# Another order of the layers' steps and another set of TensorE fillers in a one-core decoder layer

## The edit

The lane string PICKS is replaced by another interleaving of the same steps (each lane keeps its own order and its count: 608 `s`, 386 `m`, 248 `v`, 180 `d`, 155 `x` and so on), and IDLE goes from 18 entries with 83 fillers to 43 entries with 177. No other line changes.

```diff
 PICKS = (
-    "pppppppppkkpkkpppqkvppqmpkmppmmpmmpmmppppqqmmmqqqmmmmmsssmsmsssmmmsssmvmsmvvvvmqkkppmmvsssmssmssmpssmssm"
...
-    "dcddxxxcwwwwddddddwwwwwdcddxxyxddddddxxxxyyywwyywxxyyyyyy")
+    "pppppppppqkkkpkpppvpqpmmpmmpppmmppmmpppkkqqmmmmmmmmmmssmkkssmssmssmvmsssmvvqqqqvmvppmmvssmsssmsmssmssmss"
...
+    "wccccdxdcwwwwxxdddxdddcxxdddxxddddddwwwyywwyywyyyyyxxwwyy")
...
 IDLE = {
-    ("q", 0, 0, 0, 0): 4, ("k", 0, 0, 0, 0): 5, ("vx", 2): 4, ("s1", 0, 0, 8): 3, ("yT", 0, 3, 0, 0): 3,
-    ("o", 0, 3, 0): 2, ("o", 0, 3, 1): 2, ("xT", 1, 3, 0, 0): 6, ("q", 1, 3, 0, 0): 2, ("xT", 1, 3, 0, 1): 10,
-    ("q", 1, 3, 0, 1): 2, ("mT", 1, 3, 0, 0): 10, ("mT", 1, 3, 1, 0): 5, ("mT", 1, 3, 2, 0): 3,
-    ("mT", 1, 3, 3, 0): 3, ("yT", 1, 3, 0, 1): 3, ("o", 1, 3, 1): 2, ("xT", 2, 3, 0, 1): 14,}
+    ("q", 0, 0, 0, 0): 4, ("k", 0, 0, 0, 0): 5, ("xT", 0, 0, 0, 1): 11, ("s1", 0, 0, 6): 3, ("s1", 0, 0, 8): 2,
+    ("s2", 0, 0, 4, 0): 2, ("s1", 0, 3, 6): 3, ("xs1", 0, 0, 2): 5, ("s2", 1, 1, 6, 1): 2, ("s1", 2, 0, 6): 5,
+    ("mT", 0, 2, 0, 2): 5, ("xs1", 1, 0, 2): 3, ("xs1", 1, 1, 2): 1, ("mT", 1, 1, 1, 2): 3, ("mT", 0, 2, 2, 2): 2,
+    ("xs2", 1, 2, 0, 0): 2, ("mT", 1, 1, 3, 2): 3, ("xT", 2, 1, 0, 0): 2, ("s2", 3, 0, 0, 0): 8, ("s1", 3, 2, 2): 3,
+    ("xs1", 2, 1, 2): 1, ("xs1", 2, 3, 2): 4, ("yN", 3, 3, 2): 2, ("yT", 0, 3, 0, 0): 4, ("o", 0, 3, 0): 4,
+    ("o", 0, 3, 1): 2, ("xT", 1, 3, 0, 0): 6, ("q", 1, 3, 0, 0): 2, ("xT", 1, 3, 0, 1): 12, ("q", 1, 3, 0, 1): 2,
+    ("mT", 1, 3, 0, 0): 11, ("mT", 1, 3, 1, 0): 7, ("xs1", 3, 2, 0): 4, ("mT", 1, 3, 2, 0): 3, ("mT", 1, 3, 3, 0): 2,
+    ("xyN", 3, 0, 0): 1, ("mT", 1, 3, 1, 1): 4, ("xs1", 3, 2, 3): 3, ("xyN", 3, 1, 1): 3, ("xyN", 3, 2, 1): 3,
+    ("xyN", 3, 3, 1): 4, ("o", 1, 3, 1): 2, ("xT", 2, 3, 0, 1): 17,}
```

More of the change, by code:

```diff
@@ L326 @@
-    "sssmdcvsscdmddmxcsscdvvvddqscvssmsssqmdvvcccsdmsmsvvvdmscsssmsddddmdmssccddsmcddvcsssvdccmsmssdmsssdddms"
-    "vsddmmssdddmmddsvdvmmsssdvvvxxxxsxsssxxxxxxvxxssxxxvsssvssvsssvsssscsvvsssvsssvsssvsssvssrxxxxsvsssxsvvv"
-    "vxvxxrxxxyxxyyyyxxxxyyyywwwwcwyycccccwcccccwccwwdcdcwddcdccddddcccwddcddcddccccdddcdddccccdddcdddccccddd"
-    "dcddxxxcwwwwddddddwwwwwdcddxxyxddddddxxxxyyywwyywxxyyyyyy")
+    "pppppppppqkkkpkpppvpqpmmpmmpppmmppmmpppkkqqmmmmmmmmmmssmkkssmssmssmvmsssmvvqqqqvmvppmmvssmsssmsmssmssmss"
@@ new lines @@
+    "mpvsmmvmssmssmsrmssmmqppqvsmmvvmskkssmpsmppmssqqmpvvvmvmmmpmmsssmssvsssmssmvvvsmssmsmssmsvsmsvsmssmvsssm"
+    "mpmmssvsmmsssvsmmsssqvvmmqmsssqmmvvvvmsssvssmssmsssvvqksssmmsvvmsmsssmsrvqmkpsmmpmssmvssmmsssvmssmssvmss"
+    "mssvvmmssqsqmmvvvvsmssmssmsqvssmsspmmvvmssmssmsmvvvssmmssvmsssmsmsvsmssmssmsvsqsmqsmssvvvmmmsssmmpmmvvvs"
+    "mssvsssvssvssqqmvvsssmmpmmpsmmsvvvmxmssmxxmxxxsssxsssvssxsvxkxssmsmsxsvvvssmxxssmsssmxxxxvvvvqmmxqmcqmxm"
+    "msssmssvssmsssqmvsmmvvvvmssccscssccsscsmsvssccccccxmmsxcdcdmdqdmvdvccdmcdddmsmsdmssddddmdmvxdcddccdcdscs"
@@ new lines @@
+    "dccccssmssdsssvmmddcdccdscsdvccddqmddqqmmdvmddddmdmssddmdmddvvmmdmssdssvmxxmxxxxxxxxxssvsssvsssvvsssvssx"
+    "xmxxmxxxssmsxxxsmvvvmsmssmsssmsssmssvmmxsssppppppvvsssppsvvvsssvsspppppppqssqvvspqqsppvvvpmmsssmsmssmssm"
+    "vvmsmssmssmssqqmsmvmsmsssmvmsrmsvmssmssqmvmrvcvvmpmmmvvvssqmsxmsxmssmxxsmxxxmsssxvvsmqmvsmssmssmsmssvsvs"
+    "xmmxxxssvsssvssmssmxsvvvsmssmsxmsqsxmxsqqmxvvvvmmxmmxmsvsssmsmssmsssmvsmmvvvvmsccsscssccscssmvssccmmcxcc"
+    "cxccddvdccdcmmssdddmdmdvdmsmsssdddmddmvdscqddcdccdscsxdcccsmssdsssvmcddcdccmdscsdqcdmdddqmmdvmdcdddmqdms"
@@ new lines @@
+    "sddmdmddsmmdmsdvvvmmxxxxmxxxxxxxxxxxsssvsssvvssmsxssvsssxxsvxsxxvsmmssvvvmsmssmsssmsssmssxpvmmsssvsvvspp"
+    "ppsvvssspppvssspppppsppsqqqvvspppppmmssmvvvmmqsssmsvmmsssmsmssmssmqsmvmmvmsmsssmsmsssmvmssmsvvmqmsmmmrvv"
+    "vmsmssvscmsssvsvqqmvvmssmxmxmsssmsmsvvvsrssmqmvmssmxsmxsmssxssxxxsvsssmmsqvsmssvvmmsxsmssmvvvvsmssmssvss"
+    "sxqmxxssxvvssmxxxxqqmmxsmmxmmssvvmsvsmssmcvsmsmsssmsvvscssccscsscsvsscmmscscxcccxqccddmddmsvdmmsmmdddmdv"
+    "vdvcvcccsscsqmssdsssvssmddmddvvdqmddccddcsmsdvvvcmsscccssccsmssxcsmssddcdddvccssmmssdvdmddmsdmsvdssmsdds"
@@ L331 @@
+    "mdddmsmsddsmmdddvvmmsssdvvvvsssdssvsxxxxsxsssxxvvssxxxxxsssvssvvsssvsxxxssvsssvsssrssxvssxssxxssvsxxxrvv"
+    "vvvxxxxxxxyyyxycyxxxyywwwwyyyycccccccccccwccdddccwwcdddccdddcccdddccdddwccccdddcddydcwwddddcccxddcddddxc"
+    "wccccdxdcwwwwxxdddxdddcxxdddxxddddddwwwyywwyywyyyyyxxwwyy")
 ORDER = order_of(PICKS)
```

## The program it belongs to

```python
x = x + self_attention(layernorm(x))            # softmax(q k^T / 4, causal) v, then Wo
x = x + cross_attention(layernorm(x), ctx)      # softmax(q k^T / 4) v over 77 keys, then W_out
xq = fake_quant(layernorm(x), clip_x)           # scale: maximum over all of x
h = fake_quant(silu(xq @ q(w_gate).T) * (xq @ q(w_up).T), clip_down)
x = x + h @ q(w_down).T
```

## Baseline

| | before |
|---|---|
| median of 3 runs | 960.56 us (958.32 to 960.92) |
| the profiled execution | 960.92 us, span 959.0 us |
| TensorE matmul busy | 891.0 us (93%), 6002 instructions |
| VectorE busy | 711.8 us (74%) |
| ScalarE busy | 597.3 us (62%) |
| GpSimd busy | 315.5 us (33%) |
| mean granted TensorE clock | 0.982 of full |
| fillers (line 829) in the layers | 83 |

### Profiler output for the unedited kernel

The page is one execution under the profiler, slowest core; times in us unless marked ns, Lnnn a source line. Parts: engine busy times, 40 slices in busy tenths (PEclk is TensorE's granted clock), DMA queues, the critical chain, the costliest instruction groups (busy, mean ns, idle before and its releaser), DMA issues. The chain is left out here.

```text
span 959.0 us, 17271 instructions
## 1 busy us (share of the span) xinstructions
PE 891.0 (93%) x6002; PEld 442.4 (46%) x6002; DVE 711.8 (74%) x1468; ACT 597.3 (62%) x1121; POOL 315.5 (33%) x371
## 2 busy tenths in 40 slices
PE   5889999999999999999999999989999898889976
PEld 3534444365544533555445344544445354553344
DVE  4879877768678864788777928777775478778977
ACT  2336667746776576456775764557786725638974
POOL 1331432251433038124331285113611312204623
PEclk9979999999999999999999999999999999999999
DMA  5321312210222215202321223032310422014019
GB/s 175 105 86 46 121 60 67 90 37 32 92 86 60 92 43 129 66 24 78 96 75 45 89 71 104 20 68 68 103 33 24 146 86 97 26 61 159 1 15 183
DMA packets 82911, 73.35 MB, mean 76 GB/s; under 512 B 19164, under 2 KB 79657, under 8 KB 82653
## 3 DMA queue, kind: packets, MB, share of 16 engines
q1 hardware_dynamic: 77884, 68.53, 22.4%
q0 software_dynamic: 4256, 3.21, 2.6%
q10 hardware_dynamic: 688, 0.53, 0.2%
HBM read 19.76 MB, written 13.13 MB: 34 GB/s over the span
## 5 line engine op out<-in xcount | busy, mean ns | idle before, releaser
L774 ACT ACTIVATE probs<-psum 128x512 f32<-128x512 f32 (+1 forms) x608 | 310.3, 582 | 146.6 <-PE psum L970 143.8
L1147 DVE CUSTOM_DVE_ANT_0 junk<-psum,mask 128x640 bf16<-128x640 f32 (+3 forms) x256 | 251.7, 1021 | 50.2 <-PE psum L935 48.4
L970 PE MATMUL psum<-q_stack,k_stack 98*128 98x512 bf16 (+3 forms) x768 | 187.4, 331 | 6.8 <-DMA q_stack<-max_rows 3.9
L695 POOL TENSOR_SCALAR_AFFINE_SELECT probs<-probs 128x512 f32<-128x512 f32 x128 | 81.0, 639 | 341.5 <-ACT probs L774 341.1
L995 PE MATMUL psum<-probs,v_sb 128*17 128x512 f32 (+3 forms) x1536 | 153.0, 492 | 0.6 <-POOL probs L695 0.4
L1143 DVE TENSOR_REDUCE rowmax<-psum 128x4 f32<-128x512 f32 (+2 forms) x96 | 97.8, 1045 | 51.1 <-PE psum L929 50.4
L935 PE MATMUL psum<-k_stack,q_stack 96*128 96x512 bf16 (+3 forms) x512 | 128.8, 346 | 6.7 <-DVE rowmax L1147 3.5
L970 PEld LDWEIGHTS psum<-q_stack,k_stack 98*128 98x128 bf16 x768 | 63.9, 98 | 118.7 <-ACT probs L774 64.9
L895 PE MATMUL psum<-xnT,wT 128*128 128x512 f32 x192 | 91.0, 607 | 1.0 <-ACT xnT L739 0.7
L818 PE MATMUL psum<-wT,xnT 128*128 128x256 f32 x384 | 87.7, 385 | 0.9 <-ACT xnT L739 0.9
L818 PEld LDWEIGHTS psum<-wT,xnT 128*128 128x128 f32 x384 | 73.1, 193 | 14.2 <-ACT xnT L739 2.4
(11 more groups left out here) (185 smaller groups left out, 1243.4 us busy)
## 6 DMA issues: line engine op xcount, KB each, us to landing
q_stack<-q_parts SPq DMA_DIRECT2D x192, 64.0 KB, 2.6
k_stack<-k_parts SPq DMA_DIRECT2D x192, 64.0 KB, 2.6
xq_stack<-xq_parts SPq DMA_DIRECT2D x168, 64.0 KB, 2.6
xn<-in_x SPq DMA_DIRECT2D x8, 512.0 KB, 4.8
res<-in_x SPq DMA_DIRECT2D x4, 1024.0 KB, 6.4
out<-res SPq DMA_DIRECT2D x8, 512.0 KB, 2.9
normT_hbm<-xnT SPq DMA_DIRECT2D x6, 512.0 KB, 3.0
xf<-normT_hbm SPq DMA_DIRECT2D x6, 512.0 KB, 3.9
```

What stands on the lines that cost most here:

```text
L695: nc.gpsimd.affine_select(out=tile, in_=tile, compare_op=ALU.is_ge, fill=0.0, base=0, pattern=[[0, GH], [1, P]], channel_multiplier=-1).th ...
L774: nc.scalar.activation(probs[n % PROB_TILES][:, heads * k:heads * k + heads, 0:cols], bank_a(s)[:, 0:heads * cols].rearrange("p (h n) -> p ...
L970: last = nc.tensor.matmul(bank[:, cols * n:cols * n + cols], k_stack[:, slot, h, P * j:P * j + P], q_stack[:, slot, half, h, q0 - HALF * h ...
L1147: nc.vector.tensor_tensor_reduce(out=junk[D_STEPS.place(s) % 2][:, 0:keys], in0=bank_d(s)[:, 0:keys], in1=m.mask[:, T - keys:T], scale=1.0 ...
```

## Timing with the edit

Run time went up by 1.0%.

The kernel after the change is slower. Four runs of it gave 972.64 us in the median (968.44 to 973.72), against 959.92 us (958.32 to 960.92) for four of the kernel before; over all 21 runs of the kernel after (964.74 to 973.93 us, median 969.32) the ratio is 1.0103, with a 95% interval of 1.0072 to 1.0136, so it is not the quotient of the two medians above. The forecast was 954 us. The profiled execution of the kernel after is one of its quicker ones: it took 966.41 us, with a span of 964.5 us and a mean granted clock of 0.995 (before 0.982).

What follows compares the result with a forecast made beforehand. TensorE was taken to bound the layers (about 11 to 861 us). From 960.6 us, less 4 and 3 for the clock, plus 3 for fillers, less 2 for the order, came 954.6, say 954 us, range 943 to 965.

Steps and rivals of the forecast that it cites:

- The order was put down as 2 us gained: In the layers, new interleaving shifts TensorE's short waits on VectorE's maxima and copied stacks: 2 us gained, with large uncertainty.
- the other engines had slack: In the layers, ScalarE (78.42 of 120 us busy) and VectorE (89.99) were taken to have slack; no size of its own.
- The fillers were put down as 3 us lost: In the layers, 94 more fillers are 20 us of TensorE; most fall into some 39 us idle, 3 us lost.
- the clock as 7 us gained: Low-clock stretches at 48 to 72 us and near the layers' end mended by added fillers: 4 and 3 us gained.
- the later 3: Near the layers' end, 832 to 836 us at clock 0.59 and 844 to 848 at 0.70: 3 us gained.
- the first 4: At the start, about 13 us at half clock around 56 to 68 us: 3 to 5 us back, summed as 4.
- feed forward is untouched: After 861 us, feed forward was expected to stay as it was, with no gain or loss.
- The strongest way to the other side: Fillers land on ready work, middle above all; half of 20 us paid, clock returns 4: about 967 us; slower overall 0.21.

## Review

### Why the prediction was wrong

The change replaced the order of 1,929 steps of the layers and raised TensorE's fillers from 83 to 177. The main cause of the slowdown is the new order between about 230 and 765 us, from batch 0's output projection to the end of batch 3's self attention (the middle): it leaves TensorE idle some 28 us there instead of 18.8. With this part of the order alone put into the kernel before, fillers unchanged, the kernel took 966.45 us, ratio 1.0125 (1.0039 to 1.0211), and the stretch 547.7 us instead of 534.9. The kernel after without its 52 fillers between 139 us and the end of this stretch stood at 1.0099 (1.0066 to 1.0132); with this part of the order taken back as well it stood at 1.0054 (1.0023 to 1.0085), and the stretch took 533.6 us instead of 548.7.

- **The order was put down as 2 us gained. This is the step that failed.** It was written as a small term because the other engines had slack (VectorE busy 89.99 and ScalarE 78.42 of 120 us in one stretch). That slack says nothing of whether a result is there when TensorE's next instruction needs it. The order alone, with the old fillers, made the kernel 1.54% slower (974.13 us, 1.0103 to 1.0205), some 15 us. In the kernel that has the new order in this stretch alone, the loss is made of many waits, none over 2.2 us: 6.5 us for the copies that stack the cross attention's queries, none before; 4.8 us for the negated maxima, 3.5 before; 2.2 us for row maxima, 1.2 before; against that, 2.3 us for the copies of the maxima into the stacks, 3.8 before. Nine to ten microseconds of extra idle time, and 6.8 to 13.7 us at 1.2 GHz instead of 3.4 (which costs at most half of its length), make nearly all of the 11 to 14 us by which the stage is longer in the three kernels that have the new order and at most 2 of its 51 fillers in it. With the fillers in it (545.8 us) the clock stays full and the idle time is 20.5 us, but the fillers take 11 us: it comes to the same.
- **The fillers were put down as 3 us lost, as most would fall into waits, and the clock as 7 us gained: together 4 us gained.** With the old order kept, the 94 new fillers made the kernel 0.68% slower instead (964.56 us, 1.0037 to 1.0098), about 6.5 us lost with the clock's gain already in it. So this pair was wrong for the order that it was worked out on. The added fillers were taken to sit where the clock was low, but only 14 of the 94 stand before 230 us and 29 behind 765; 51 stand between, where the clock had been full but for 3.4 us, and there more than half of their 11 us was paid (541.1 us instead of 534.9). In the new order the pair came near: all the new fillers together helped it, 1.0103 against 1.0154 with the old ones, some 5 us, though the two intervals overlap; and taking 52 of them out changed nothing (968.33 us, ratio 1.0099), as the waits and 13.7 us at half clock came in their place. They fit the order that they came with; they don't make it good.
- **Of the clock's 7 us the later 3 held, the first 4 did not.** In the tail, from 765 us on, the clock rose from 0.95 to 1.00 and the stage shrank from 111.3 to 107.9 us; the three profiled kernels with the new order and the new fillers there took 107.9 to 108.7 us, the three with the old ones 109.5 to 112.5, and the two with only one of them new 110.9 and 111.9. At the start the half-clock stretch of 54 to 68 us in the kernel before is not a property of its program: two kernels that share every step with it up to 223 us ran there at 1.00 and reached the same point 7.2 us earlier (222.6 us against 229.8). What looked mendable at the start was chance, as far as three traces show it.
- **No term stood for the start as a place of loss, and it is one.** The four profiled kernels with the new start (two filler tables, one of them with a seam between two orders) needed 228.5 to 233.0 us, with 6.8 to 10.2 us at half clock in each. The old start took 222.6 us in two kernels that the clock spared, 229.8 in the one that it hit, and 226.2 with the 14 added fillers (3 us of TensorE) and a full clock. In the two profiled executions compared first, 229.8 and 229.9 us, the loss is hidden, as the one before was hit. How it divides between order, fillers and chance is not shown. It fits what is left with the old order back in the middle (1.0054), where the start took 233.0 us, 3 of them at the seam.
- **That feed forward is untouched was right.** It took 82.9 us from its first maximum before and 80.9 after, with 6.8 and 3.1 us of it at half clock, which explains the difference.
- **The strongest way to the other side was named with 967 us:** fillers where TensorE had work ready, half of them paid, 4 us of clock given back. For the old order that is nearly what was measured (964.56 us). It is not why the kernel after is slow: with the 52 fillers of the middle taken out it stayed at 968.33 us. That 967 lies near the outcome is luck.

Sum by stage of the two profiled executions, after less before: start 0, middle +10.9, tail -3.4, feed forward -2.0, together +5.5 us of span. Over all runs it is more, about 10 us. The two executions differ from their like: the one after (966.41 us) was 3 us quicker than the median of its 21 runs, and the one before (960.92 us, clock 0.982) was among the slower ones, as eighteen of its later runs had clocks of 0.981 to 0.994 and took 949.9 to 963.1 us.

What stays open: what the waits cost one by one. The longest new one has a reason that the traces name: the new order asks for the third score tile of a cross attention 9.2 to 9.3 us after the copies for it begin to be issued, they are there after 9.6 to 10.9 us, and the old order asks 10.0 to 13.3 us after and does not wait. No run moved these steps alone, and it wasn't tried whether the copies issued earlier would give the 6.5 us back or let the next wait appear.

The Trainium skill's page "TensorE: Matmul & The Clock Gate" (Part 1) says that the array is throttled by default and that activity releases it, and that the number of slow matmuls at the start differs between runs of one kernel. The traces agree with both. The first matmuls of the kernel before, and then the same ones of the kernel with the new order in the middle alone, where the granted clock of the profile shows no fall in either:

```profile
12.76 1.91 PE L829 MATMUL psum<-mask,identb 128*128 128x512 bf16 x4
14.47 3.12 PE L895 MATMUL psum<-xnT,wT 128*128 128x512 f32 x4
```

```profile
12.74 1.55 PE L829 MATMUL psum<-mask,identb 128*128 128x512 bf16 x4
14.13 1.88 PE L895 MATMUL psum<-xnT,wT 128*128 128x512 f32 x4
```

Four fillers took 1.91 us here and 1.02 at 25.84 us, and the four products behind them 3.12 us in one execution and 1.88 in the other. The same page gives 215.7 ns from start to start for 512 columns at full clock; in the kernel after eleven fillers took 2.54 us and two 0.59, so (2.54 - 0.59) / 9 = 217 ns each.

### What to carry to other kernels

A reordering that keeps every engine's work is judged by TensorE's idle time between two events that bound the same work, not by the busy shares of the other engines; here TensorE was over 96% busy in the stretch before the change, and 9 us more of short waits outweighed what the clock gave back. A filler tuned for one order should be tried with the old order and without it: one that costs nothing can be a sign of a wait that the order made, and not of a good place. And before a clock drop in one profile is counted as something to win, compare several executions: the drop may be chance.

### What the runs showed of the hardware that was not expected

- The same steps with the same fillers reached one point at 222.6 us in two kernels and at 229.8 us in a third. Of the 7.2 us, about 1.5 were lost in the first matmuls (the two fences above: from 11.0 us on alike, then 1.91 against 1.55 us and 3.12 against 1.88). Most of the rest is the stretch from 54.5 to 68.2 us, in which the granted clock was 0.50 in the third kernel and 1.00 in the others. The busy time ahead of it, from 40 to 54.5 us, first of the kernel that was hit, then of one that was spared:

```profile
40.00:54.50 14.50, 11.22 (x46) 4.38 (x44) 13.82 (x30) 5.20 (x9) 12.40 (x13) 1.00 0.30 101
```

```profile
40.00:54.50 14.50, 10.98 (x44) 4.07 (x42) 13.78 (x29) 4.53 (x9) 12.17 (x13) 1.00 0.29 99
```

  TensorE was busy 11.22 us ahead of the fall and 10.98 where none came: the busy share doesn't tell which execution is hit.
- Single executions of one program spread by 13 us (949.9 to 963.1), and the quick ones tend to have the higher clock (0.994 at 949.9, 0.981 at 963.1). An effect of 5 us needs many runs or a stage that can be cut out of the trace: the middle stretch of the same order came out as 534.9 and 533.6 us in two kernels, and the new one as 545.8, 546.0, 547.7 and 548.7 in four.
